# A four-layer graph network in one kernel: the values' fourth round alone, tables loaded in groups, and the adjacency turned in its first reading

## The chip, the cores and the metric

The kernel runs on one core of a Trainium2 chip. The metric is the device time of one launch in microseconds. Five engines work side by side, each on its own list of instructions: TensorE (PE, its weight loads as PEld), VectorE (DVE), ScalarE (ACT), GpSimd (POOL) and SyncE (SP), which here only starts transfers. They wait for each other by semaphores.

## The reference

A graph of N = 2708 nodes with 128 features, and a dense adjacency matrix of zeros and ones in float32. Four layers, each with a residual and a layer norm behind it:

```python
# layer 0: adj_n @ x @ W + b, relu
a_hat = adj + eye;  d = rsqrt(sum(a_hat, axis=-1))
h = relu(((a_hat * d[:, None] * d[None, :]) @ x) @ W + b)
# layer 1: attention of a graph attention network, with adj.T as mask
# layer 2: h = 8 features per head, 128 heads of n x n
q = (x @ Wq.T).reshape(d, n, h); k, v alike
a = einsum('dnh,dmh->dnm', q, k) * scale + adj + adj
out = einsum('dnm,dmh->dnh', softmax(a, axis=2), v)
out.reshape(n, h * d) @ Wo.T
# layer 3: relu(A_norm @ (H @ W.T + b))
# after each: x = layernorm(x + layer(x))
```

The weight of the time is in layer 2: 128 heads, each a softmax over a full 2708 x 2708 matrix, to which the adjacency is added twice before the exponential.

## The kernel before

Nodes are cut into T = 22 tiles of 128 (the last has 20), and columns into NB = 6 blocks of 512 (the last has 148).

**Layer 0.** The adjacency is read once for the row sums (`rs_in`, four tiles of rows per block; VectorE sums them, L1285). Then it is read again block by block (`load_adj`); TensorE turns it in pieces of 128 x 128 (L680) into a ring of four buffers, ScalarE and VectorE copy the turned pieces out in alternation (L1010, L1317), TensorE multiplies each with the scaled features (L668), and SyncE stores each to `adj_t` in memory, 256 KB at a time (L425). The layer norm runs over all 22 tiles at once behind the last block. Layer 3 reads `adj_t` back, six blocks of 22 pieces, and has the same product (L979) with a norm by group of four tiles.

**Layer 2.** The columns of the softmax's queries are taken in six blocks: four *wide* ones (`MAIN`: 4 tiles of 128, w = 512) and two *narrow* ones (`REST`: 3 tiles of 110, w = 330). In each block all 128 heads run, one after the other: 512 wide and 256 narrow heads. A head has 11 units (`unit`, L820) of two key tiles each. In a unit TensorE makes two logit matmuls (L815). An even unit starts from the adjacency, which ScalarE has copied into PSUM beforehand (`seed`, L1097, from `adj_turned`); an odd one gets it on one side by transposes (L837, from `adj_natural`) and on the other by VectorE's addition (L1440). ScalarE takes the exponential (L1119). The values are multiplied in six rounds of four 32-column matmuls (`values`, L847), round 5 at half width; `rounds_at` says behind which unit each stands: round 0 at unit 3, 1 at 5, 2 at 7, and rounds 3 and 4 together at unit 10; round 5 comes at unit 0 of the next head (`old_rounds`), and ScalarE then copies the sums out (`keep_sums`, L1107). Between the units stand the scores (L810: 24 in a wide head, 18 in a narrow one) of the head after next, of which VectorE takes the maxima (L1423) with `adj_rows`, the rows of the adjacency. `spread` deals the scores to the units. Two heads are the body of a loop (`two_heads`, `pipeline`).

**Change of block.** `adj_rows`, `adj_turned` and `adj_natural` hold the block's share of the adjacency. SyncE loads the rows (`load_rows`, L496) behind the old block's last maximum (`part_done`), and all 17 transfers of the two tables (`load_tables`, L499) when ScalarE has drained at the end of the old block (`tables_free`); TensorE, VectorE and ScalarE each wait for all 17 on one semaphore (`tables_in`).

The order of the work is written out by hand; no planner sets it. SyncE issues all transfers from one queue, in the order of `step`.

Of the kernel before, what the change touches and what calls it, by code (L numbers as in the profile page):

```python
# [23 lines left out]
ALU = mybir.AluOpType  # L24
# [3 lines left out]
P = 128  # L28
# [36 lines left out]
def program(nc, x, adj, w0, b0, w1, att_src, att_dst, wq, wk, wv, wo, w3, b3, ident_in, out):  # L65
    ctx = ExitStack()
    with ctx:
# [65 lines left out]
        aT = ring[:, 0:4 * BW].rearrange("p (r n) -> p r n", r=4)  # L133
# [9 lines left out]
        for name, size in SIZES:  # L143
# [18 lines left out]
        wraw = work[:, 0:3 * 1024].rearrange("p (w t f) -> p w t f", w=3, t=HD)  # L162
        wo_raw = work[:, 3072:4096]
        w1_raw = work[:, 4096:4224]
        w3_raw = work[:, 4224:4352]
# [7 lines left out]
        late = arena[:, BIG_W + W_AT:BIG_W + MEM_W + RING_W]  # L173
        TURNED_W = T * BW
        turned_block = [late[:, 0:TURNED_W].rearrange("p (c n) -> p c n", c=T),
                        bigf[:, 0:TURNED_W].rearrange("p (c n) -> p c n", c=T)]
# [19 lines left out]
        rs_in = [sem(f"rs_in{j}") for j in range(2)]  # L196
# [3 lines left out]
        gp = {}  # L200
        for L in (0,):
            gp[L] = dict(adj=[sem(f"g{L}_adj_in{j}") for j in range(2)], y=sem(f"g{L}_y_ready"),
                         tr=sem(f"g{L}_turned"), act=sem(f"g{L}_kept_by_act"), dve=sem(f"g{L}_kept_by_dve"),
                         mm=sem(f"g{L}_chunk_done"), g=sem(f"g{L}_product_ready"), gs=sem(f"g{L}_product_kept"),
                         out=sem(f"g{L}_tile_out"), z=sem(f"g{L}_tile_taken"))
# [17 lines left out]
        turned_out = [sem(f"turned_out{r}") for r in range(4)]  # L223
        at_clear = sem("at_clear")
        rows_in = [sem(f"rows_in{t}") for t in range(BT)]
        tables_in, tables_free = sem("tables_in"), sem("tables_free")
# [21 lines left out]
        turned_in = [sem(f"turned_in{j}") for j in range(2)]  # L248
        l3_made, l3_kept, l3_turned, l3_taken = sem("l3_made"), sem("l3_kept"), sem("l3_turned"), sem("l3_taken")
# [29 lines left out]
        TABLES = 17  # L279

        def block_number(kind, b):

            return b if kind is MAIN else MAIN.blocks + b

# [62 lines left out]
        def old_rounds(before, u):  # L347

            return (ROUNDS - 1,) if u == 0 else ()
# [9 lines left out]
        def kept_turned(c):  # L359

            return c < T
# [1221 lines left out]
```

## Time and profile before

| | us |
|---|---|
| median of 3 runs | 14487.93 (14487.86 to 14506.92) |
| profiled execution | 14484.62 |
| its span | 14482.8 |
| TensorE busy | 13404.9 (93%) |
| TensorE's weight loads | 5763.1 (40%) |
| VectorE busy | 12402.5 (86%) |
| ScalarE busy | 12329.7 (85%) |
| GpSimd busy | 4835.2 (33%) |

The busy time of an engine is the sum over its instructions, and says nothing about what they wait for. Weight loads lie beside matmuls. PEclk is TensorE's granted clock as a share of full speed. The costliest groups on the page are VectorE's maxima (16896 of 621 ns), the exponentials (8448 of 916 ns), the scores (16893 of 361 ns), the logits (16896 of 357 ns), the seeds (4608 of 927 ns) and the values (36864, 4018.4 us in all).

### The profile page before, as it was taken

How to read it: one execution, taken by the hardware profiler on the slowest of the kernel's cores; microseconds unless marked ns; L12 is line 12 of the kernel's file. 1: busy time of each engine (PE TensorE's matmuls, PEld its weight loads, DVE VectorE, ACT ScalarE, POOL GpSimd, SP SyncE). 2: the span in 40 equal slices, each digit the busy share in tenths (PEclk: the TensorE clock that was granted, in tenths of full speed). 3: DMA queues.
4: the chain of work that ended last, by engine and by line, in shares of the span. 5: the costliest groups of instructions: out<-in, count | busy, mean ns of one | idle time of the engine just before them, and what ended most of it. 6: DMA issues, size and time to landing. Idle time of an engine off the chain costs nothing. (4 is left out here: it accounts for less than half of the span.)

```text
span 14482.8 us, 289919 instructions
## 1 busy us (share of the span) xinstructions
PE 13404.9 (93%) x87490; PEld 5763.1 (40%) x87490; DVE 12402.5 (86%) x39688; ACT 12329.7 (85%) x14237; POOL 4835.2 (33%) x9237
## 2 busy tenths in 40 slices
PE   5889999999999998999999899999989999899998
PEld 3333333333333333333333333333334444444445
DVE  3778888888888887888888788888879999799995
ACT  1679999988999998999999899999989999799994
POOL 0023333333333333333333333333333333333331
PEclk8889999999999999999999999999999999999999
DMA  6442222232222222222222222222223233323334
GB/s 270 162 113 60 60 60 60 59 72 68 55 54 55 54 55 80 55 55 55 55 55 55 80 55 55 55 55 54 54 73 74 74 74 74 83 74 74 74 74 142
DMA packets 1185411, 1071.50 MB, mean 74 GB/s; under 512 B 723066, under 2 KB 1019018, under 8 KB 1175786
## 3 DMA queue, kind: packets, MB, share of 16 engines
q1 hardware_dynamic: 1185318, 1070.34, 28.7%
q8 instruction: 48, 0.79, 0.0%
q14 instruction: 45, 0.37, 0.0%
HBM read 974.25 MB, written 107.16 MB: 75 GB/s over the span
## 5 line engine op out<-in xcount | busy, mean ns | idle before, releaser
L1423 DVE CUSTOM_DVE_ANT_0 arena<-psP,arena 128x452 f32<-128x452 f32 (+3 forms) x16896 | 9861.3, 621 | 1522.7 <-PE psP L810 1373.8
L1119 ACT ACTIVATE arena<-psS 128x1024 f32<-128x1024 f32 (+1 forms) x8448 | 7650.7, 916 | 1211.2 <-PE psS L815 1037.8
L815 PE MATMUL psS<-arena 75*128 75x512 bf16 (+1 forms) x16896 | 5289.3, 357 | 490.8 <-ACT psS L1097 464.7
L810 PE MATMUL psP<-arena 72*128 72x452 bf16 (+1 forms) x16893 | 5397.1, 361 | 297.3 <-DVE part_max L1423 284.7
L1097 ACT ACTIVATE psS<-arena 128x1024 f32<-128x1024 f32 (+1 forms) x4608 | 4271.9, 927 | 291.8 <-DMA arena<-adj_t 145.7
L847 PE MATMUL psO<-arena 128*32 128x512 f32 (+4 forms) x36864 | 4018.4, 523 | 0.0
L810 PEld LDWEIGHTS psP<-arena 72*128 72x128 bf16 (+1 forms) x16893 | 1748.5, 106 | 4019.8 <-DVE part_max L1423 2404.1
L1242 POOL TENSOR_TENSOR arena<-arena 9x512 f32<-9x512 f32 (+1 forms) x2304 | 2626.5, 1140 | 184.1
L1440 DVE TENSOR_TENSOR psS<-psS,arena 128x512 f32<-128x512 f32 (+1 forms) x3840 | 2425.8, 632 | 89.2 <-PE psS L815 89.0
L815 PEld LDWEIGHTS psS<-arena 75*128 75x128 bf16 x16896 | 1566.8, 99 | 1824.4 <-ACT psS L1097 1162.1
L837 PE MATMUL psS<-ident,arena 128*128 128x128 f32 (+1 forms) x14080 | 2122.6, 269 | 0.0
L837 PEld LDWEIGHTS psS<-ident,arena 128*128 128x128 f32 (+1 forms) x14080 | 1782.0, 141 | 471.8 <-issue 8.1
L1240 POOL COPY arena<-arena 9x512 f32<-9x512 f32 (+1 forms) x2304 | 1272.7, 552 | 1426.3 <-ACT arena L1107 628.1
L847 PEld LDWEIGHTS psO<-arena 128*32 128x32 f32 x36864 | 805.6, 108 | 1794.1 <-issue 1565.0
L1217 POOL COPY arena<-arena 128x168 f32<-128x168 f32 x768 | 249.1, 324 | 3675.8 <-DMA arena<-v_tiles 3675.8
L1423 DVE DVE_READ_ACCUMULATOR2_ANT part_max<- 128x1 f32 (+1 forms) x16896 | 1398.9, 83 | 0.0
L1223 POOL CAST cut_parts<-neg_max 128x4 bf16<-128x4 f32 x768 | 141.8, 185 | 3212.5 <-DVE neg_max L1430 3211.3
L1107 ACT ACTIVATE arena<-psO 128x512 f32<-128x512 f32 (+1 forms) x768 | 406.1, 529 | 1.4 <-ACTq L1106 1.3
L1195 POOL MEMSET arena<- 128x108 bf16 (+6 forms) x12 | 8.4, 698 | 752.8 <-DVE arena L1387 571.1
L1010 ACT ACTIVATE arena<-psS 128x512 f32<-128x512 f32 (+1 forms) x66 | 37.1, 562 | 164.0 <-PE psS L680 111.8
L1229 POOL TENSOR_TENSOR cut_parts<-cut_rest,cut_parts 128x4 bf16<-128x4 f32 x768 | 154.4, 201 | 61.3
L1225 POOL TENSOR_TENSOR cut_rest<-neg_max,cut_parts 128x4 f32<-128x4 f32 x768 | 154.0, 201 | 62.0
(131 smaller groups left out, 2589.5 us busy)
## 6 DMA issues: line engine op xcount, KB each, us to landing
arena<-k_parts SPq DMA_DIRECT2D x1536, 380.8 KB
arena<-q_parts SPq DMA_DIRECT2D x3072, 24.0 KB
arena<-v_tiles SPq DMA_DIRECT2D x768, 88.0 KB, 3.0
arena<-in_adj SPq DMA_DIRECT2D x20, 2708.0 KB, 12.8
arena<-in_adj SPq DMA_DIRECT2D x38, 1354.0 KB, 8.6
adj_t<-arena SPq DMA_DIRECT2D x105, 256.0 KB, 2.0
arena<-q_parts SPq DMA_DIRECT2D x1536, 15.5 KB
arena<-adj_t SPq DMA_DIRECT2D x15, 1536.0 KB
```

The costliest lines, as they stand in the source:

```text
L810: pe.matmul(psP[0:r, c % 3, 0:w], q_max[s.j][0:KQ, t * P:t * P + r], k_max[s.j][0:KQ, cc * CW:cc * CW + w], start=True, stop=True).then_in ...
L815: return pe.matmul(psS[:, pair(s.j, u) + x, 0:kind.w].rearrange("p (t n) -> p t n", t=kind.nt), k_exp[s.j][0:KQ + 3, c * P:(c + 1) * P], q ...
L837: pe.matmul(psS[:, pair(s.j, u), t * r:(t + 1) * r], adj_natural[0:r, t, u // 2, :], ident[0:r, 0:r], start=(t == 0), stop=False, is_trans ...
L847: mm = pe.matmul(psO[32 * g:32 * g + 32, n0:n1], vpad[s.j][:, c, :], probs[:, c // 2, c % 2, n0:n1], start=(rnd == 0), stop=last, skip_gro ...
L1097: act.activation(psS[:, slot:slot + 2, 0:w], adj_turned[:, seed_at(u):seed_at(u) + 2, 0:w], ACT.Copy)\
L1107: act.activation(obuf[s.j][:, 0:s.kind.w], psO[:, 0:s.kind.w], ACT.Copy).then_inc(o_kept, 1)
L1119: act.activation(probs[:, u, :, 0:w], psS[:, slot:slot + 2, 0:w], ACT.Exp, scale=2.0)\
L1217: pool.tensor_copy(vpad[s.j][:, 0:T - 1, 0:HD], vraw[s.j][:, 0:T - 1, :])
L1240: pool.tensor_copy(moved_sums, o[32 * g:32 * g + HD + 1, 0:w]).then_inc(fold_step, 1)
L1242: ins = pool.tensor_tensor(sums, sums, moved_sums, ALU.add)
L1423: dve.tensor_tensor_reduce(junk[0:r, c % 3, 0:w], psP[0:r, c % 3, 0:w], adj_rows[0:r, t, cc * CW:cc * CW + w], 1.0, LOWEST, ALU.add, ALU.m ...
L1440: dve.tensor_tensor(psS[:, bank, 0:w], psS[:, bank, 0:w], adj_turned[:, add_at(u), 0:w], ALU.add)\
```

## The change

Four things change.

1. In wide heads round 3 stands at unit 9, between two scores, and round 4 alone at unit 10.
2. In narrow heads the rounds run in pairs: (0,1) at unit 5, (2,3) at unit 9, (4,5) at unit 1 of the next head; the sums are copied out at its unit 2.
3. At a change of block a tile of rows is loaded when its last maximum of the old block is taken (`rows_left`), and the tables come in six groups, each on its own semaphore, group e when value round e of the old block's last head is done (`tables_left`); only the sixth waits for ScalarE's drain. The engines wait for a group where they first use it. For this the last-but-one pair of heads is taken out of the loop.
4. In layer 0 the adjacency is read once: four buffers of one row tile each, VectorE sums the tile while TensorE turns it; ScalarE alone keeps the turned pieces in two block buffers, each stored to `adj_t` when full, in five transfers. The product then takes the blocks in the order 4, 5, 0, 1, 2, 3: the first two are still there, the other four are loaded again. Layers 0 and 3 share the product and the norm by group.

```diff
         def old_rounds(before, u):
-            return (ROUNDS - 1,) if u == 0 else ()
+            if before.kind is MAIN:
+                return (ROUNDS - 1,) if u == 0 else ()
+            return (ROUNDS - 2, ROUNDS - 1) if u == 1 else ()
         def rounds_at(s, u):
-            return {3: (0,), 5: (1,), 7: (2,), 10: (3, 4)}.get(u, ())
+            if s.kind is MAIN:
+                return {3: (0,), 5: (1,), 7: (2,), 9: (3,), 10: (4,)}.get(u, ())
+            return {5: (0, 1), 9: (2, 3)}.get(u, ())
...
-                with eng.Fori(1, LAST) as k:
+                with eng.Fori(1, LAST - 1) as k:
                     body(Step(kind, b, k - 1, 1), heads_of(kind, b, k), heads_of(kind, b, k + 1), None)
+                body(Step(kind, b, LAST - 2, 1), heads_of(kind, b, LAST - 1), heads_of(kind, b, LAST), None)
...
+        def wait_tables(eng, s, u):
+            e = u // 2
+            eng.wait_ge(tables_in[e], TABLES[e] * (block_number(s.kind, s.b) + 1))
+            settle(eng)
...
+            for n in range(T):
+                if n + NAT < T:
+                    sp.wait_ge(tile_turned, GROUPS * (n + 1))
+                    sp.wait_ge(rs_done, n + 1)
+                    load_natural(n + NAT)
+                if n % BT == BT - 1 or n == T - 1:
+                    sp.wait_ge(tile_kept, GROUPS * (n + 1))
+                    store_turned(n // BT)
+            for j in range(2):
+                sp.wait_ge(turned_out[j], 80 * (NB // 2))
+            for i in range(2, NB):
+                sp.wait_ge(sums_made[0], i - 1)
+                for part in range(4):
+                    load_turned(0, i, part)
...
-                if rows_of_next:
-                    sp.wait_ge(part_done, s.number + 2)
-                    settle(sp)
-                    load_rows(rows_of_next, [0])
                 if n1:
                     maxima_out(n1)
-                if rows_of_next:
-                    load_rows(rows_of_next, [1])
                 if n3:
                     load_max(n3)
+                if rows_of_next:
+                    early = s.kind.nt - 1
+                    if rows_of_next.kind.nt > early:
+                        sp.wait_ge(part_done, s.number + 2)
+                        settle(sp)
+                        load_rows(rows_of_next, [early])
...
+                if after:
+                    for t in range(min(kind.nt - 1, ahead[0].kind.nt)):
+                        sp.wait_ge(rows_left, rows_left_until(kind, b) + t + 1)
+                        settle(sp)
+                        load_rows(ahead[0], [t])
...
                 if after:
+                    for e in range(5):
+                        sp.wait_ge(tables_left, 5 * block_number(kind, b) + e + 1)
+                        settle(sp)
+                        load_tables(ahead[0], e)
                     sp.wait_ge(tables_free, block_number(kind, b) + 1)
                     settle(sp)
-                    load_tables(ahead[0])
+                    load_tables(ahead[0], 5)
...
-                        if u == 0 and before:
+                        if u == (0 if s.kind is MAIN else 2) and before:
                             act.wait_ge(pv_rounds, ROUNDS * turn + ROUNDS)
                             keep_sums(before)
-                        if u == UNITS - 2 and n1 and not (turn == 1 and after):
+                        if u == UNITS - 2 and n1:
                             act.wait_ge(exp_done[s.j], u + 1)
+                            if turn == 1 and after:
+                                wait_tables(act, n1, 0)
                             seed(n1, 0)
...
                 if after:
                     act.drain().then_inc(tables_free, 1)
-                    act.wait_ge(tables_in, 16 * TABLES * (block_number(*after) + 1))
-                    seed(then[0], 0)
...
+                if leaving and cc == NC - 1 and t < s.kind.nt - 1:
+                    dve.drain().then_inc(rows_left, 1)
```

How the instructions stand now, from the order of the two programs. First TensorE from the odd unit 9 of a wide head to its last score. L810 is a score, L815 a logit, L847 a matmul of the values; in the changed kernel these are L859, L864 and L898. Before:

```order
L815 MATMUL psS<-arena 128x512
L810 MATMUL psP<-arena 128x452 x2
L815 MATMUL psS<-arena 128x512 x2
L810 MATMUL psP<-arena 128x452
L847 MATMUL psO<-arena 32x512 x8
L810 MATMUL psP<-arena 128x448
```

After:

```order
L864 MATMUL psS<-arena 128x512
L859 MATMUL psP<-arena 128x452
L898 MATMUL psO<-arena 32x512 x4
L859 MATMUL psP<-arena 128x452
L864 MATMUL psS<-arena 128x512 x2
L859 MATMUL psP<-arena 128x452
L898 MATMUL psO<-arena 32x512 x4
L859 MATMUL psP<-arena 128x448
```

Round 3 has moved in front of the logits of unit 10, between two scores; round 4 stays where both were.

Next TensorE in a narrow head from its unit 8 on to the half round. Before:

```order
L810 MATMUL psP<-arena 110x452 x2
L815 MATMUL psS<-arena 128x330 x2
L810 MATMUL psP<-arena 110x448
L847 MATMUL psO<-arena 32x330 x8
L815 MATMUL psS<-arena 128x330 x2
L810 MATMUL psP<-arena 110x452 x2
L847 MATMUL psO<-arena 32x166
L847 MATMUL psO<-arena 32x164
```

After:

```order
L859 MATMUL psP<-arena 110x452
L898 MATMUL psO<-arena 32x330 x8
L859 MATMUL psP<-arena 110x452
L864 MATMUL psS<-arena 128x330 x2
L859 MATMUL psP<-arena 110x448
L864 MATMUL psS<-arena 128x330 x2
L859 MATMUL psP<-arena 110x452 x2
L864 MATMUL psS<-arena 128x330
L888 MATMUL psS<-ident,arena 128x110 x3
L864 MATMUL psS<-arena 128x330
L859 MATMUL psP<-arena 110x452
L898 MATMUL psO<-arena 32x330 x4
```

The pair (2,3) stands at unit 9 and no round at unit 10; the round that ends this piece is round 4, at unit 1 of the next head, with the half round right behind it.

Last SyncE at the change between two wide blocks, the first of the old block's last two heads. `in_adj` with 128x2708 is one tile of rows. Before:

```order
L496 DMA arena<-in_adj 128x2708
L521 DMA max_rows<-cut_turned 128x32
L496 DMA arena<-in_adj 128x2708
L465 DMA arena<-q_parts 24x512 x3
L469 DMA arena<-k_parts 72x1x2708
L475 DMA arena<-q_parts 24x512 x3
L479 DMA arena<-k_parts 72x1x2708
L527 DMA arena<-max_rows 3x16x32
L496 DMA arena<-in_adj 128x2708 x2
```

After:

```order
L542 DMA arena<-in_adj 128x2708 x3
L566 DMA max_rows<-cut_turned 128x32
L511 DMA arena<-q_parts 24x512 x3
L515 DMA arena<-k_parts 72x1x2708
L542 DMA arena<-in_adj 128x2708
L521 DMA arena<-q_parts 24x512 x3
L525 DMA arena<-k_parts 72x1x2708
L572 DMA arena<-max_rows 3x16x32
```

Three tiles of rows now stand ahead of the step, and the fourth behind the first loads of it.

## Rows read from the trace of the kernel before

**Rows 1.** Stages by start:end: length, busy time (instructions), PEclk, DMA share, GB/s.
```profile
0.00:100.70 100.70, 6.78 (x34) 5.58 (x34) 63.85 (x23) 9.15 (x36) 0.55 (x6) 0.74 0.88 347
100.70:353.30 252.60, 186.20 (x836) 114.11 (x837) 72.84 (x104) 40.90 (x74) 0.00 (x0) 0.86 0.65 248
...
3303.00:5713.00 2410.00, 2286.88 (x14366) 907.66 (x14365) 2139.59 (x6926) 2188.62 (x2269) 861.90 (x1511) 1.00 0.22 55
5713.00:5809.00 96.00, 65.19 (x352) 24.55 (x351) 53.47 (x171) 53.71 (x56) 20.70 (x38) 0.80 0.47 149
...
10779.00:12456.00 1677.00, 1615.69 (x12877) 812.74 (x12875) 1543.35 (x5373) 1512.71 (x2252) 645.96 (x1500) 1.00 0.30 74
```

**Rows 2.** Timeline, end of a wide head: start, length, engine, line [idle before].
```profile
3029.70 0.35 PE L810 MATMUL psP<-arena 72*128 72x452 bf16 x1
...
3030.98 0.36 PE L810 MATMUL psP<-arena 72*128 72x448 bf16 x1
...
3032.88 0.55 PE L810 MATMUL psP<-arena 72*128 72x452 bf16 x2
...
3033.84 1.01 ACT L1119 ACTIVATE arena<-psS 128x1024 f32<-128x1024 f32 x1
...
3033.96 0.60 PE L815 MATMUL psS<-arena 75*128 75x512 bf16 x2 [0.53 <-ACT psS L1097]
...
3034.40 0.36 PE L810 MATMUL psP<-arena 72*128 72x452 bf16 x1
...
3034.68 1.92 PE L847 MATMUL psO<-arena 128*32 128x512 f32 x16
...
3036.54 0.36 PE L810 MATMUL psP<-arena 72*128 72x448 bf16 x1
...
3037.44 1.02 ACT L1119 ACTIVATE arena<-psS 128x1024 f32<-128x1024 f32 x1 [0.59 <-PE psS L815]
```

**Rows 3.** Timeline of ScalarE, wide block: the copy that closes a head.
```profile
4011.83 0.58 ACT L1107 ACTIVATE arena<-psO 128x512 f32<-128x512 f32 x1
...
4050.08 0.58 ACT L1107 ACTIVATE arena<-psO 128x512 f32<-128x512 f32 x1
```

**Rows 4.** The same over the second change of block, with its longest wait.
```profile
5675.64 0.58 ACT L1107 ACTIVATE arena<-psO 128x512 f32<-128x512 f32 x1
...
5784.23 1.03 ACT L1097 ACTIVATE psS<-arena 128x1024 f32<-128x1024 f32 x1 [18.84 <-DMA arena<-adj_t]
...
5827.40 0.58 ACT L1107 ACTIVATE arena<-psO 128x512 f32<-128x512 f32 x1
```

**Rows 5.** Waits from 3200 to 12,600 us: total, times, longest.
```profile
ACT psS L1097 <- DMA arena<-adj_t: 85.2, 5, 18.8
DVE arena L1423 <- DMA arena<-in_adj: 84.3, 14, 8.9
```

**Rows 6.** Timeline of one narrow head.
```profile
11999.77 0.43 ACT L1107 ACTIVATE arena<-psO 128x330 f32<-128x330 f32 x1
...
12001.72 0.76 PE L847 MATMUL psO<-arena 128*32 128x330 f32 x8
...
12002.42 0.40 PE L810 MATMUL psP<-arena 72*110 72x452 bf16 x1
...
12009.96 1.32 PE L847 MATMUL psO<-arena 128*32 128x330 f32 x16
...
12011.21 0.45 PE L815 MATMUL psS<-arena 75*128 75x330 bf16 x2
...
12013.18 0.43 ACT L1107 ACTIVATE arena<-psO 128x330 f32<-128x330 f32 x1
```

**Rows 7.** Timeline of layer 0's first matmuls and of layer 3.
```profile
38.96 1.33 PE L654 MATMUL psS<-ident,arena 128*128 128x128 f32 x5 [38.96 <-DMA adst<-in_L_gnn_att_dst]
...
14364.64 20.73 PE L979 MATMUL psS<-arena 128*128 128x512 f32 x44
...
14458.25 0.69 DVE L1506 TENSOR_TENSOR xn<-arena,stat 128x512 f32<-128x512 f32 x1
```

More of the change, by code:

```diff
@@ L457, in _ @@
                 sp.wait_ge(pj_out[j], stores_of(j))
-            for r in range(4):
-                sp.wait_ge(turned_out[r], 16 * turned_stores(NB * T + r))
             sp.wait_ge(at_clear, CLEARED)
@@ L589, in _ @@
             tile_values(0, 0)
-            load_tables(s0)
+            for e in range(6):
+                load_tables(s0, e)
             maxima_out(s0)
@@ L636, in _ @@
             for b in range(2, NB):
-                sp.wait_ge(l3_made, b - 1)
-                for piece in range(4):
-                    load_turned(b, piece)
+                sp.wait_ge(sums_made[3], b - 1)
+                for part in range(4):
+                    load_turned(3, b, part)
                 store_group(b - 2)
@@ L712, in turn_features @@
                     mm.then_inc(xt_turned, 1)
-            product(0, [(w_kept, len(w_jobs()))])
+            product(0, [gs[:, j, :] for j in range(2)])
             turn_features(0)
@@ L887, in two_heads @@
                         for rnd in rounds_at(s, u):
-                            if rnd == ROUNDS - 2:
+                            if u == UNITS - 1:
                                 pe.wait_ge(exp_done[s.j], UNITS - 1)
-                            values(s, rnd)
+                            values(s, rnd, turn == 1 and after)
                         for n, c in here[early:]:
@@ L1024, in keep_features @@
                     act.activation(xT[:, q * BW:q * BW + w], psS[:, q % 4, 0:w], ACT.Copy).then_inc(xt_kept, 1)
-            product(0)
-            norm(0)
+            for n in range(T):
+                for g in range(GROUPS):
+                    keep_turned(n, g)
+            act.wait_ge(deg, 1)
+            act.activation(stat[:, 1, :], stat[:, 0, :], ACT.Sqrt).then_inc(deg, 1)
+            product(0, [gs[:, j, :] for j in range(2)], 0)
             keep_features(0)
@@ L1038, in _ @@
             act.wait_ge(ad_kept, NB)
-            for r in range(4):
-                act.wait_ge(turned_out[r], 16 * turned_stores(NB * T + r))
             def make_relu(s):
@@ L1064, in _ @@
             keep_reciprocals(1)
-            norm(1)
+            norm(0)
             keep_features(1)
@@ L1389, in _ @@
             dve.wait_ge(gz_added, NB)
-            norm(1)
+            norm(0)
             for t in range(T):
@@ L1473, in two_heads @@
                             n += 1
-                            largest(*jobs[x], n, after and jobs[x][0] is then[0])
+                            largest(*jobs[x], n, after and jobs[x][0] is then[0], rows_leave(s))
                             if x == len(jobs) - 1:
```

466 lines of the change are left out of this document (208 added, 258 removed).

## The prediction

> **What bounds the kernel now.** I read the table of stages first, then one head of a wide block on the timeline, the same for a narrow block, the waits, the block changes and last the two graph-convolution layers. Layer 2 fills all but the first 0.8 and the last 0.3 milliseconds. Inside a wide block TensorE is busy 2286.88 of 2410 us, ScalarE 2188.62, VectorE 2139.59 [rows 1]: three engines within 7% of each other, so what one head loses, it loses in short waits of the one for the other. Around a change of block the share of all three falls (65.19, 53.71 and 53.47 of 96 us), and so does the granted clock (0.80) [rows 1]. Layer 0 takes the first 353.3 us, in two passes over the adjacency: 347 GB/s at a share of 0.88 while the row sums are made, and 248 GB/s at 0.65 in the turning pass [rows 1].
>
> A wide head takes 19.13 us on average: two heads lie between 4011.83 and 4050.08 [rows 3]. The waits of one head sit at its end. There TensorE stands 0.53 us for the seed of unit 10, then runs rounds 3 and 4 of the values as one piece of 16 matmuls, and the first exponential of the next head then waits 0.59 us for its logits [rows 2].
>
> **Wide blocks: round 3 alone at unit 9.** A single round pushes the next score back: score 3029.70, next score 3030.98, so 1.28 us where two neighbouring scores stand 0.19 apart (the pair at 3032.88 takes 0.55, one alone 0.36) [rows 2]. A pair of rounds takes 2.14 (3034.40 to 3036.54) [rows 2]. Splitting it costs TensorE 2 x 1.28 - (2.14 + 0.19) = 0.23 us. Against that, the first half moves into the 0.53 us hole. I replace the pieces with their own lengths: score 20 at 3032.88 as now; round 3 behind it; score 21 at 3034.16; logits of unit 10 at 3034.36 in place of 3033.96 (their seed is ready when the wait in the rows ends, at 3033.96); score 22 at 3034.80; round 4 at 3035.08, whose exponential of unit 9 ended at 3033.84 + 1.01 = 3034.85 [rows 2]; last score at 3036.08 in place of 3036.54. The next head's logits, and with them the exponential at 3037.44, come 0.46 us earlier. ScalarE is free at 3037.44 - 0.59 = 3036.85, so 0.13 of its 0.59 us of idleness stays [rows 2]. 512 wide heads x 0.46 = 235 us less. Bounds: the whole idleness goes, 0.59 x 512 = 302 less; nothing returns and the split is paid, 0.23 x 512 = 118 more. I take the placed schedule, which is built from neighbouring rows; it is a bit generous, as no engine is given a wait of its own elsewhere.
>
> The Trainium skill speaks against the split ("TensorEngine Tiling (Array Packing)", Key Properties): "Changing tiling mode (not just tile) drains the TensorE", and the round's 32-column matmuls stand between scores in the full array, so there would be one more pair of changes per head. The trace agrees that there is a charge, the 0.23 us above. If that charge came without the filled hole the change would lose here; this is the first rival.
>
> **Narrow blocks: pairs.** Before, a narrow head has three single rounds, one pair, and the half round: five pieces; after, three: (0,1), (2,3) and, in the next head, (4,5). A single round holds the next instruction for 0.70 us (12001.72 to 12002.42), a pair 1.25 (12009.96 to 12011.21) [rows 6]. Each merge thus frees 0.15 us of TensorE directly and about 0.09 of score spacing, 0.24 in all, two merges 0.48 us per head. But a head is 13.41 us long (11999.77 to 12013.18) [rows 6], and in the table of stages all three engines run at 90 to 96% [rows 1]: while a pair runs, no logits are made, and ScalarE, whose units take about 1.1 us, runs dry for one more stretch at units 5 and 9. Laying the pieces of the new order by hand I get 13.35 to 13.40 us, plus about 0.12 at every second head, where the loop turns (an estimate of mine, worth 31 us in all and no more than the bounds below). I take +0.08, so 256 x 0.08 = 20 us more. Bounds: 0.48 freed, 123 less; two stretches of 0.25 and no gain, 0.5 x 256 = 128 more.
>
> **Changes of block.** Now: rows are loaded behind the last maximum of the old block, and VectorE waits 84.3 us in 14 waits for them; all 17 table transfers go out after ScalarE has drained, and ScalarE waits 85.2 us in 5 waits, 18.8 at the longest [rows 5]. Across the second change six heads take 5827.40 - 5675.64 = 151.76 us [rows 4] against 6 x 19.13 = 114.8, an excess of 37.0. The other four, read in the same way from the same instruction (narrow heads against 13.41), give 34.9, 36.6, 48.4 and 50.3: 207.2 us in all. This is more than the 169.5 us of the two waits, since the engines lose their overlap and TensorE its full clock (0.80 in the wide change, [rows 1]).
> After: a row tile is loaded as soon as its last chunk of the old block is through VectorE, about four units ahead of use in the wide blocks, and VectorE never waited more than 8.9 us for one [rows 5] even with the load issued late. Table group e goes out when value round e of the last head is done, one to two units ahead of ten; only group 5 still waits for the drain, and it is needed at unit 10, some 17 us later. ScalarE's wait of 18.84 us [rows 4] goes. What is late next is SyncE's queue: the table groups stand behind the last steps' loads of q, k and values. In wide blocks I leave 2 us per change; into the first narrow block 4, as 13.4 us of head give less cover; between the narrow ones 11, since there I read SyncE's issues of a step as ending 11 us into a head of 13.4, so that group 0 would land 2 to 3 us late and row tile 0 about 2, with TensorE at half clock behind it. Sum 21; gain 207 - 21 = 186. Bounds: 207, and 186 - 90 = 96 if the tables come as late as now by half of 18 us per change and two narrow changes in full. Behind the new waits for a group stand ScalarE's seeds and VectorE's adds, so a late group stops all three.
>
> **Layer 0.** Before, it ends for us at 353.30, when the stage ends [rows 1]. After: four tiles (5.5 MB) land as the first ones did, at about 17 us; weights behind them. Before, they stood behind 11.1 MB and were there at 38.96 [rows 7]; 5.5 MB less at the stage's full rate (347/0.88 = 394 GB/s) is 14 us earlier, 25; then 6 to 7 us of turning weights. So tiles are turned from about 34, and the buffers hold back the fifth load to 39. From there 18 tiles read (25 MB at 394) and four blocks stored (22.2 MB at 248/0.65 = 381) take 63 + 58 = 121 us: the last tile is there at 160, turned at 165, y0 at 167. A product block is 20.73 us for 44 matmuls [rows 7]; four wide and the short one (6.5), as the others repeat: 188, 194.5; then the first reload of a block, which can only start once a buffer is free at 188, takes up to 20 us (in layer 3 the same reload never stopped the products), 208; four more blocks 291; the last tiles and one group norm, 5.2 us to its last step at 14458.25 plus 0.69 and the copies [rows 7], 300. Gain 53 us. Bounds: the turning pass gets no faster than TensorE at half clock and the reloads run at 195 GB/s, 28 us per block: gain 15; all at full rate without the hole, gain 75.
>
> **The rest.** The first block's tables: the first head waits for the maxima, not for tables, so 0. Rounds 4 and 5 of the last head at the very end: under 2 us, 0. Layer 3 keeps its loads and blocks; four small operations for one in a group, about 0.5 us at the end.
>
> Sum against the profiled execution's 14484.62 us: -235 + 20 - 186 - 53 = -454, so 14030.6. That execution lies 3.3 under the median of the runs, so **14034 us**.
>
> **Rivals.**
> Split without return: in wide blocks the wait moves on to ScalarE or VectorE, and 0.23 is paid. For it: three engines within 7%. Against: 0.59 of ScalarE's idleness is named by the row. 14034 + 235 + 118 = 14387; half way, 14210.
> Narrow pairs starve ScalarE by 0.5 a head: 14034 - 20 + 128 = 14142. For it: 90% busy engines without slack. Against: each merge frees TensorE.
> Tables or rows still late: SyncE's single queue. 14034 + 90 = 14124. For it: steps and table loads share the queue. Against: about ten microseconds of lead in the wide ones.
> Slower: the split in the wide blocks costs more than the rest gives. One mechanism: round 3 at unit 9 delays logits 10 by 0.40 us, the exponential of unit 10 slips past the seed of the next head, and every unit of the next head follows it. The other parts give 219 us, so it decides from 219/512 = 0.43 us per head on, and is slower by 0.2% from 0.49. At 0.6 us a head the time is 14034 + 235 + 307 = 14576. Against: that is more than twice the charge the rows show, and unit 10's exponential is queued behind a seed already.
>
> **How the numbers follow.** My forecast 0.66; split without or with half its return 0.13; narrow pairs 0.09; late tables 0.09; slower 0.03. The forecast's own range is 13950 to 14110 (0.1 us in a wide head is 51 us); with the neighbours I give 13940 to 14175, which leaves out some of the first rival and the last. A measurement of this kernel can tell 0.2% (29 us) from nothing. Faster 0.96, within 0.2% 0.01, slower 0.03.
>
> **What would show it.** On the changed kernel's timeline a wide head near 18.67 us (two in 37.3), with the 0.59 us wait of ScalarE down to about 0.1 and two rounds 1.28 us apart; a narrow head near 13.5; no wait of ScalarE or VectorE over 5 us for a transfer except between the narrow blocks; the turned features at about 300 us. If the wide head is still 19.1, or the changes keep more than 10 us each, the prediction is wrong.

## The result and the profile after

The changed kernel takes 14093.86 us in the median (14090.43 to 14102.0, 4 runs), the kernel before 14487.9. The ratio is 0.9726, with a 95% interval of 0.9709 to 0.9743: 394 us less, where 454 were forecast. The profiled execution has a span of 14100.1 us, 382.7 under the span before, and the accounts below are made against these two spans.

The page's line of busy times, kernel after. It answers to the table ahead of the prediction:

```profile
PE 13411.9 (95%) x87490; PEld 5732.1 (41%) x87490; DVE 12462.4 (88%) x39683; ACT 12318.1 (87%) x14308; POOL 4830.1 (34%) x9238
```

The engines do the same work (TensorE 13404.9 before, 13411.9 now) in less time. What has gone is waiting. The stages of the kernel after, from the table of stretches, with the columns of [rows 1] (layer 0 in three pieces, the second wide block, two pieces of its end, the two narrow blocks' middle):

```profile
0.00:40.00 40.00, 13.10 (x87) 11.54 (x88) 11.89 (x4) 13.58 (x48) 1.01 (x7) 1.00 0.71 256
40.00:160.00 120.00, 55.92 (x400) 51.69 (x400) 50.01 (x17) 52.35 (x111) 0.00 (x0) 0.72 1.03 391
160.00:302.00 142.00, 120.95 (x387) 61.29 (x385) 37.36 (x79) 8.87 (x24) 0.00 (x0) 0.91 0.65 234
...
3233.00:5500.00 2267.00, 2211.91 (x13839) 861.16 (x13837) 2083.39 (x6680) 2109.28 (x2186) 830.24 (x1458) 1.00 0.22 56
5530.00:5550.00 20.00, 15.01 (x93) 5.60 (x91) 14.95 (x50) 14.81 (x16) 6.80 (x12) 1.00 0.77 235
5550.00:5560.00 10.00, 9.54 (x36) 4.21 (x40) 5.68 (x18) 6.11 (x7) 4.96 (x6) 0.51 0.69 212
10440.00:12040.00 1600.00, 1522.59 (x12065) 774.09 (x12064) 1452.04 (x5040) 1403.34 (x2111) 609.10 (x1406) 1.00 0.30 72
```

In the wide block TensorE is now busy 2211.91 of 2267 us, 97.6%, in place of 94.9% [rows 1]. In layer 0 the transfers run at a share of 1.03 and 391 GB/s through the whole turning (40 to 160 us). The two pieces 5530 to 5560 show that one change of block still hurts: the clock is at 0.51 behind it.

A head is closed by ScalarE's copy (L1140 now). Taking all 768 of these copies from the timeline, I get the accounts of the whole change:

| | before | after | difference | forecast |
|---|---|---|---|---|
| first copy (layers 0 and 1, start of layer 2) | 837.8 | 785.7 | -52.1 | -53 |
| a wide head, mean | 19.136 | 18.677 | -0.46 x 512 = -235 | -235 |
| a narrow head, mean | 13.416 | 13.657 | +0.241 x 256 = +62 | +20 |
| five changes of block, over their heads | 199.9 | 40.6 | -159.3 | -186 |
| from the last copy to the end | 227.9 | 229.0 | +1 | 0 |
| sum | | | -383 | -454 |

(The rest to the span's -382.7 is rounding and heads that are in none of the rows. Over a change is the time of the six heads around it, the old block's last three and the new one's first three, less three mean heads of each block. The means are of 120 heads of a block.)

The end of a wide head, kernel after, timeline: start, length, engine and line, idle time before. These answer to [rows 2]:

```profile
3656.59 1.07 PE L898 MATMUL psO<-arena 128*32 128x512 f32 x8
...
3657.59 0.36 PE L859 MATMUL psP<-arena 72*128 72x452 bf16 x1
...
3657.79 0.60 PE L864 MATMUL psS<-arena 75*128 75x512 bf16 x2
...
3658.50 0.16 PEld L898 LDWEIGHTS psO<-arena 128*32 128x32 f32 x8 [0.40 <-ACT arena L1152]
3658.51 1.06 PE L898 MATMUL psO<-arena 128*32 128x512 f32 x8
...
3659.26 2.16 ACT L1152 ACTIVATE arena<-psS 128x1024 f32<-128x1024 f32 x2
...
3659.50 0.36 PE L859 MATMUL psP<-arena 72*128 72x448 bf16 x1
...
3659.70 0.60 PE L864 MATMUL psS<-arena 75*128 75x512 bf16 x2
```

Round 3 stands at 3656.59, the next score 1.00 us on, logits of unit 10 at 3657.79, then round 4. It does not wait for the seed any more. TensorE's weight load waits 0.40 us for the exponential of unit 9 instead, but beside matmuls. The two exponentials (the last of this head, the first of the next) stand as one row of 2.16 us, where they were 1.01 and 1.02 with 0.59 between them: about 0.1 us is left. Two heads, from the same timeline of ScalarE; between these two rows lie 37.35 us, where 38.25 lay in [rows 3]:

```profile
3662.42 0.58 ACT L1140 ACTIVATE arena<-psO 128x512 f32<-128x512 f32 x1
...
3699.77 0.58 ACT L1140 ACTIVATE arena<-psO 128x512 f32<-128x512 f32 x1
```

The waits of VectorE and ScalarE for transfers from 3000 to 12,500 us, kernel after, beside [rows 5]: total, times, longest.

```profile
DVE arena L1451 <- DMA arena<-in_adj: 18.7, 8, 5.4
...
ACT psS L1130 <- DMA arena<-in_adj: 5.0, 5, 2.9
```

84.3 us have become 18.7, and 85.2 have become 5.0.

Layer 0, timeline of TensorE, kernel after: first matmul, first product, first product from a reloaded block, turned features:

```profile
26.44 7.05 PE L697 MATMUL psS<-ident,arena 128*128 128x128 f32 x34 [26.44 <-DMA adst<-in_L_gnn_att_dst]
...
169.03 21.88 PE L742 MATMUL psS<-arena 128*128 128x512 f32 x44 [5.84 <-DVE arena L1377]
...
210.69 6.76 PE L742 MATMUL psS<-arena 128*128 128x512 f32 x10 [11.32 <-DMA arena<-adj_t]
...
305.22 4.95 PE L760 MATMUL psS<-ident,xn 128*128 128x128 f32 x22 [6.42 <-DVE xn L1371]
```

The weights are there at 26.44, in place of 38.96 [rows 7]; the features are turned at 305.22, in place of 353.30.

### The profile page after: what moved, and what is told of

Its sections match the earlier page's. It is cut to its first block and busy times, and to the rows that moved or that the text cites. A ratio compares the mean times of both kernels' runs of the same rounds, so it can differ in the third digit from the quotient of the medians.

```text
span 14100.1 us, 289877 instructions
## 1 busy us (share of the span) xinstructions
PE 13411.9 (95%) x87490; PEld 5732.1 (41%) x87490; DVE 12462.4 (88%) x39683; ACT 12318.1 (87%) x14308; POOL 4830.1 (34%) x9238
## 5 line engine op out<-in xcount | busy, mean ns | idle before, releaser
L1451 DVE CUSTOM_DVE_ANT_0 arena<-psP,arena 128x452 f32<-128x452 f32 (+3 forms) x16896 | 9979.4, 622 | 1155.3 <-PE psP L859 1008.2
L859 PE MATMUL psP<-arena 72*128 72x452 bf16 (+1 forms) x16893 | 5521.1, 362 | 265.6 <-DVE part_max L1451 240.1
L864 PE MATMUL psS<-arena 75*128 75x512 bf16 (+1 forms) x16896 | 5272.2, 356 | 176.4 <-ACT psS L1130 120.2
L898 PE MATMUL psO<-arena 128*32 128x512 f32 (+4 forms) x36864 | 4008.3, 522 | 1.4 <-ACT arena L1152 1.2
L859 PEld LDWEIGHTS psP<-arena 72*128 72x128 bf16 (+1 forms) x16893 | 1737.9, 105 | 4408.0 <-DVE part_max L1451 3414.3
L864 PEld LDWEIGHTS psS<-arena 75*128 75x128 bf16 x16896 | 1596.2, 99 | 1262.1 <-ACT psS L1130 393.4
L898 PEld LDWEIGHTS psO<-arena 128*32 128x32 f32 x36864 | 805.3, 108 | 1680.3 <-issue 1057.6
L1140 ACT ACTIVATE arena<-psO 128x512 f32<-128x512 f32 (+1 forms) x768 | 405.9, 529 | 1.3 <-ACTq L1139 1.3
L742 PE MATMUL psS<-arena 128*128 128x512 f32 (+2 forms) x528 | 212.3, 557 | 17.2 <-DMA arena<-adj_t 11.3
```

Of the source, the lines that this page charges most:

```text
L742: pe.matmul(psS[:, i % 2, 0:cols_of(b)], y[0:r, c, :], turned_block[i % 2][0:r, c, 0:cols_of(b)], start=(c == 0), stop=False, skip_group_c ...
L859: pe.matmul(psP[0:r, c % 3, 0:w], q_max[s.j][0:KQ, t * P:t * P + r], k_max[s.j][0:KQ, cc * CW:cc * CW + w], start=True, stop=True).then_in ...
L864: return pe.matmul(psS[:, pair(s.j, u) + x, 0:kind.w].rearrange("p (t n) -> p t n", t=kind.nt), k_exp[s.j][0:KQ + 3, c * P:(c + 1) * P], q ...
L898: mm = pe.matmul(psO[32 * g:32 * g + 32, n0:n1], vpad[s.j][:, c, :], probs[:, c // 2, c % 2, n0:n1], start=(rnd == 0), stop=last, skip_gro ...
L1140: act.activation(obuf[s.j][:, 0:s.kind.w], psO[:, 0:s.kind.w], ACT.Copy).then_inc(o_kept, 1)
L1451: dve.tensor_tensor_reduce(junk[0:r, c % 3, 0:w], psP[0:r, c % 3, 0:w], adj_rows[0:r, t, cc * CW:cc * CW + w], 1.0, LOWEST, ALU.add, ALU.m ...
```

## The experiments

All are the changed kernel (14093.9 us) with one thing altered, the last two with two. Heads are means over 120 of a block, in the profiled run. "Kernel 3" below is that of experiment 3.

**1. Wide rounds together again** (`wide_pair_at_10`)

```diff
-                return {3: (0,), 5: (1,), 7: (2,), 9: (3,), 10: (4,)}.get(u, ())
+                return {3: (0,), 5: (1,), 7: (2,), 10: (3, 4)}.get(u, ())
...
-                            if u == UNITS - 1:
+                            if rnd == ROUNDS - 2:
```

(The second line keeps TensorE's wait for the exponential of unit 9 ahead of round 4 alone.)

> The changed kernel (14093.9 us) with the wide heads' rounds 3 and 4 together at unit 10 again, all else as changed. Theory A (round 3 at unit 9 fills TensorE's wait for the seed, worth 0.46 us a wide head): the wide head goes back from 18.67 to 19.13 us, 512 heads, so 14094 + 233 = about 14327 us. Theory B (the gain of the wide heads came from elsewhere, as the loads and the unrolled loop): under 14150 us.

Measured: 14333.02 us, ratio to before 0.9889 (0.9873 to 0.9906); the wide head 19.13 to 19.14. The whole 0.46 us goes back with this one edit, and 239 us with it. Theory B falls.

**2. Wide rounds split, but not into the wait** (`wide_split_at_10`)

```diff
-                return {3: (0,), 5: (1,), 7: (2,), 9: (3,), 10: (4,)}.get(u, ())
+                return {3: (0,), 5: (1,), 7: (2,), 10: (3, 4)}.get(u, ())
...
+                        if u == UNITS - 1 and s.kind is MAIN:
+                            values(s, ROUNDS - 3, turn == 1 and after)
                         for n, c in here[0:early]:
                             score(n, c, freed)
...
                             if u == UNITS - 1:
                                 pe.wait_ge(exp_done[s.j], UNITS - 1)
+                                if rnd == ROUNDS - 3:
+                                    continue
                             values(s, rnd, turn == 1 and after)
```

> The changed kernel, with round 3 of the wide heads at unit 10 too, but ahead of that unit's first score, and round 4 behind it: the two are split, yet no round stands in the wait for the seed of unit 10. Theory A (the hole is what pays; a split by itself costs 0.23 us): the wide head at 19.13 + 0.23 = 19.36 us, 14094 + 233 + 118 = about 14445 us. Theory C (the two halves pay because a shorter piece keeps ScalarE fed, wherever it stands): 18.7 to 18.9 us a head, 14100 to 14200 us.

Measured: 14455.48 us, ratio 0.9975 (0.9965 to 0.9986); the wide head 19.37 to 19.39, against 19.13 with the pair: 0.24 to 0.25, 122 us in all. The timeline of this kernel:

```profile
3937.61 0.60 PE L864 MATMUL psS<-arena 75*128 75x512 bf16 x2 [0.54 <-ACT psS L1134]
...
3938.15 1.07 PE L898 MATMUL psO<-arena 128*32 128x512 f32 x8
...
3939.14 0.36 PE L859 MATMUL psP<-arena 72*128 72x452 bf16 x1
...
3939.44 1.06 PE L898 MATMUL psO<-arena 128*32 128x512 f32 x8
...
3940.44 0.36 PE L859 MATMUL psP<-arena 72*128 72x448 bf16 x1
...
3941.34 1.02 ACT L1156 ACTIVATE arena<-psS 128x1024 f32<-128x1024 f32 x1 [0.84 <-PE psS L864]
```

The logits of unit 10 still wait 0.54 us for the seed, the two rounds follow at 3938.15 and 3939.44, the last score comes 0.25 us later behind the logits than with the pair, and ScalarE's wait has grown from 0.59 to 0.84 us. So the split costs what the rows of before gave it (0.23), and the place pays 0.7.

**3. Narrow rounds as before** (`narrow_as_before`)

```diff
-            return {5: (0, 1), 9: (2, 3)}.get(u, ())
+            return {3: (0,), 5: (1,), 7: (2,), 10: (3, 4)}.get(u, ())
...
-                        early = 2 if u == 0 and s.kind is MAIN else 1
+                        early = 2 if u == 0 else 1
...
-                        if u == (0 if s.kind is MAIN else 2) and before:
+                        if u == 0 and before:
```

(with round 5 at unit 0 again. `early` is the number of scores that stand at unit 0 ahead of the old head's round; the changed kernel has one in a narrow head, this one two, as before.)

> The changed kernel with the narrow heads' rounds where they were before (0, 1, 2 alone at units 3, 5, 7, 3 and 4 together at 10, round 5 at unit 0 of the next head, sums copied at its unit 0). Theory A (pairs cost, since no logits are made for 1.3 us and ScalarE runs dry): the narrow head back from 13.65 to 13.41, 256 heads, 14094 - 61 = about 14033 us. Theory D (the narrow heads are longer for another reason, such as the waits at the turn of the loop or the loads): 14080 to 14100 us.

Measured: 14042.25 us, ratio 0.9689 (0.9673 to 0.9706); the narrow head 13.42. Theory A's number holds: the new narrow order costs 52 us between medians, 62 by the heads. The edit takes back all pairs at once, and does not say which of them costs; the rows do, in the next section.

**4. Narrow rounds as the wide ones** (`narrow_as_wide`): all alone at 3, 5, 7, 9 and 10, and round 5 at unit 0 of the next head, with `early` and the copy of the sums as in kernel 3.

> The changed kernel with the wide order in the narrow heads too: all rounds alone, at units 3, 5, 7, 9 and 10. If filling the wait for unit 10's seed (0.42 us here) pays in the narrow heads as in the wide: 13.41 - 0.2 to 0.3 = about 13.15 us a head, 14094 - 128 = about 13966 us. If every further piece costs its 0.24 us and ScalarE and VectorE (12.1 and 12.4 us busy of 13.4) set the end: 13.4 to 13.65, 14033 to 14094 us.

Measured: 14027.85 us (14004.05 to 14063.06), ratio 0.968 (0.966 to 0.9699); narrow heads 13.26 to 13.28. The same step that pays 0.46 in a wide head pays 0.15 here. That lies between the two expectations (a gain of 0.2 to 0.3, or none). ScalarE's timeline says why: before, the first exponential of a head waited 0.39 to 0.41 us for its logits; here it waits 0.1 us in the one head of the loop, but still 0.40 in the other, the first behind the turn of the loop, so the place pays in every second head only. The time is less low than the heads alone would make it: the gain by heads over kernel 3 is 38 us, that of the medians 14. The fifth change of block took 55 us over its heads in the profiled run (25 in kernel 3); see the last section.

**5. Only the last pair kept** (`narrow_last_pair`): rounds 0 to 3 alone at units 5, 6, 7 and 9; (4,5) at unit 1 of the next head.

> The changed kernel with narrow heads whose rounds 0 to 3 stand alone, at units 5, 6, 7 and 9, while (4,5) stay together at unit 1 of the next head. It tells apart what lengthens the narrow head from 13.41 to 13.65 us. If the pairs in the middle do it: about 13.3 us a head, 14094 - 90 = about 14004 us. If the pair at unit 1, with the copy of the sums behind it and the turn of the loop next to it, does it: 13.6 to 13.8 us a head, 14080 to 14130 us.

Measured: 14196.08 us, ratio 0.9794 (0.9779 to 0.9809); the narrow head 14.06. Worse than both readings. This kernel also crowds three rounds into units 5 to 7, so the 0.4 us by which the head grew are not the price of unpairing. ScalarE's timeline keeps them apart. Around the three crowded rounds it waits 0.17, 0.48 and 0.60 us in each head, 1.25 in all; behind (4,5) at unit 1 it waits 0.55 us in one head of the loop and 0.46 in the other, about as in the changed kernel (0.44 and 0.68). So the pair at unit 1 costs a wait of its own, and the test says nothing of the pairs in the middle.

**6. The block loop written out** (`blocks_unrolled`)

```diff
-            with eng.Fori(1, MAIN.blocks - 1) as b:
+            for b in range(1, MAIN.blocks):
                 block_of(MAIN, b, Step(MAIN, b - 1, LAST, 1))
-            block_of(MAIN, MAIN.blocks - 1, Step(MAIN, MAIN.blocks - 2, LAST, 1))
```

> The changed kernel with the loop over the second and third wide block (on all engines but SyncE) written out. In the changed kernel the second change of block, the one that is that loop's turn, holds TensorE's sequencer for 5 us while the tables are on their way, and half clock follows: 24.3 and about 24 us for two heads of 18.67, in every variant so far. Theory E (the loop's turn fetches code behind the table loads): without the turn the second change costs as the first and third, under 2 us, so 14094 - 10 = about 14084 us. Theory F (it is the data, the maxima or q and k, that come late there): the second change stays at about 12 us over, 14094 us.

Measured: 14113.98 us, ratio 0.9738 (0.9725 to 0.9751), 20 us more, not 10 less. The heads say why. The second change costs nothing over its heads (-0.2 us in place of 11.7), as theory E wants. But the narrow heads went from 13.65 and 13.66 to 13.76 and 13.79. Nothing in their order of instructions differs, only where they lie in the program. Two things make up the growth. At the turn of the inner loop ScalarE's wait is 0.80 us where it was 0.68, once in two heads, 0.12 x 128 = 15 us; no other wait of ScalarE in the pair of heads changed. And eight single heads, 24 to 30 heads apart, take 15.3 us, 1.6 over, 13 us in all; in one of them the granted clock is 0.51 from 12,392 to 12,394.7 us, though TensorE is busy all the while. What starts these is not shown.

```profile
11426.91 1.33 ACT L1151 ACTIVATE arena<-psS 128x660 f32<-128x660 f32 x2 [0.81 <-DVE psS L1471]
```

**7. Rows loaded late again** (`rows_late`): the tiles of rows at their old places behind the last maximum.

> The changed kernel with the rows of the next block loaded as before: all behind the old block's last maximum, at the same places between the other loads. Theory G (the rows' early issue saves what VectorE waited, 84 us of waits before): 14094 + 70 to 85 = 14164 to 14180 us, with waits of VectorE of 3 to 9 us back. Rival (the early tables did it all, the rows being hidden behind them): within 15 us of 14094.

Measured: 14172.07 us, ratio 0.9779 (0.9764 to 0.9794), 78 us more. VectorE's waits for rows in this kernel, total, times, longest:

```profile
DVE arena L1448 <- DMA arena<-in_adj: 87.8, 15, 9.5
```

That is the 84.3 us of [rows 5] come back. Theory G.

**8. Table groups let go late** (`tables_late`)

```diff
                 if after:
+                    sp.wait_ge(tables_left, 5 * block_number(kind, b) + (5 if kind is MAIN else 4))
+                    settle(sp)
                     for e in range(5):
```

> The changed kernel with all table groups let go only when the last value round of the old block's last head that can be waited for is done (round 4; round 3 in the narrow blocks); the groups and their semaphores stay, and so do the rows. Theory H (the early issue is what saves): ScalarE waits some 8 to 12 us for the first group at each of five changes, and half clock adds some: 14094 + 50 to 90 = 14144 to 14184 us. Theory I (the split into groups with own semaphores saves, since the first one lands soon): 14094 + 15 to 40 = 14109 to 14134 us.

Measured: 14130.76 us, ratio 0.9749 (0.9734 to 0.9764), 37 us more. ScalarE's waits for tables in this kernel:

```profile
ACT psS L1132 <- DMA arena<-in_adj: 38.2, 8, 9.0
```

Before, they were 85.2 us, 18.8 at the longest [rows 5]; with groups that go late they are 38.2 and 9.0. The first table transfer does go about as late as it did: at the second change it is issued 2.7 us after the start of the exponential of unit 9, in the kernel before 2.2 us after it, in the changed kernel 4.5 us ahead of it. So of the 80 us of waits that went, 47 were saved by waiting for a group and not for all, and 33 by sending early: theory I, at the upper end of its range. In time, the changes cost 64 us over their heads here, 41 in the changed kernel.

**9. No block kept in layer 0** (`none_resident`): the product in the order 0 to 5, all six blocks loaded again.

> The changed kernel with layer 0's product in the order 0 to 5 and every block loaded again from memory, none used from where it was turned. The product then starts when the stores are out (about 175 us) and a block of 5.5 MB is back (15 us more), 190 in place of 169, but the 11 us wait for the first reload goes, and the short block comes last: about 190 + 5 x 21 + 6.5 + 9 = 311 us for the turned features in place of 305, so 14094 + 6 = 14100 us. If the two blocks kept in place were worth their whole 7.2 MB of reading: 14094 + 20.

Measured: 14109.55 us, ratio 0.9733 (0.9718 to 0.9748), 16 us more. First product and turned features in this kernel:

```profile
196.23 22.12 PE L743 MATMUL psS<-arena 128*128 128x512 f32 x44 [32.84 <-DMA arena<-adj_t]
...
316.50 4.95 PE L761 MATMUL psS<-ident,xn 128*128 128x128 f32 x22 [4.29 <-DVE xn L1372]
```

The product starts at 196.23 in place of 169.03, and the features are turned 11.3 us later, where 6 were expected: the first reload took 6 us longer than I had allowed, right behind the stores. The blocks kept in place are worth 11 us of the gain in layer 0, out of 52. No run separates the rest, the pass that is gone, the earlier weights and the stores in five transfers.

**10 and 11. The two together** (`wide_and_unrolled`, `before_and_unrolled`): the narrow orders of kernels 4 and 3 with the block loop written out.

> All rounds alone in the narrow heads too (13.26 us a head there, 14028 us) and the block loop written out (which took 12 us out of the second change but made narrow heads 0.12 us longer). If the longer narrow heads go with the pair at unit 1 next to the loop's turn: 14028 - 12 = about 14016 us. If they come from where the code lies: 14028 - 12 + 30 = 14046 us.

> The narrow heads' rounds as before (13.42 us a head, 14042 us) and the block loop written out. By the first reading 14042 - 12 = about 14030 us, with narrow heads of 13.42; by the second 14060 us.

Measured: 14003.94 us (13989.26 to 14025.48), ratio 0.966 (0.9647 to 0.9673); and 14026.42 us (14019.39 to 14050.92), ratio 0.9675 (0.9662 to 0.9688). The narrow heads are 13.27 to 13.29 and 13.42 to 13.44, so the growth of kernel 6 does not come with these orders. It goes with the changed narrow order, and in kernel 6 the wait that grew is the one at unit 1 behind the turn of the loop; in these two ScalarE has the copy of the sums at unit 0, and no wait there. The written-out loop did not make every second change free: it costs 0.7 us over its heads in kernel 10, but 5.4 in kernel 11, where ScalarE waits 2.16 us for a table. `wide_and_unrolled` is the fastest kernel of this study, 90 us under the changed one.

## Why the prediction was right, and where it was off

All four terms of the sum had the right sign, and two of them were off in size, both to the slower side (42 and 27 us). They did not make up for each other: the account of the profiled executions is 71 us short of the forecast, the medians are 60 short (the profiled execution is the slowest of the four), and the time came out near the slow end of the range of 13950 to 14110.

**Wide blocks: right in mechanism and size.** -235 forecast, -235 by the heads. Round 3 did go into the wait for the seed, the head came down by the forecast 0.46, and kernels 1 and 2 separate the parts: the hole pays, the split by itself costs 0.24 against the forecast 0.23. The prediction names a rule of the Trainium skill ("TensorEngine Tiling (Array Packing)", Key Properties), that a change of tiling mode drains TensorE. Kernel 2 agrees that one more pair of changes has a price; that the price is the drain was not tested apart. The rival in which nothing returns is kernel 2, which came out at 14455 where the rival had 14387: its wide heads are nearly as the rival had them (19.38 against 19.36), and most of the 68 us are the narrow heads' and the changes' two misses.

**Narrow blocks: the term was mis-sized, +20 forecast, +62 measured.** The step that failed is "Each merge thus frees 0.15 us of TensorE directly and about 0.09 of score spacing", together with the two stretches at units 5 and 9 in which ScalarE was to run dry. Nothing was freed in sum, and the dry stretches are elsewhere. A hundred narrow heads before, and a hundred after, in the table of stretches:

```profile
11000.30:12341.30 1341.00, 1291.95 (x10299) 650.13 (x10299) 1235.07 (x4299) 1209.62 (x1800) 516.75 (x1200) 1.00 0.30 74
```

and

```profile
10600.00:11965.00 1365.00, 1299.24 (x10300) 660.51 (x10300) 1238.75 (x4301) 1197.01 (x1801) 520.02 (x1200) 1.00 0.30 72
```

TensorE's busy time is 12.92 us a head before and 12.99 after; ScalarE's work got shorter by 0.13 us, and its idle time longer by 0.37. Where it is idle stands in its timeline. First one head before: the waits behind round 0, behind round 2 and behind the pair (3,4).

```profile
12003.13 0.72 ACT L1119 ACTIVATE arena<-psS 128x660 f32<-128x660 f32 x1 [0.31 <-PE psS L815]
...
12007.85 0.72 ACT L1119 ACTIVATE arena<-psS 128x660 f32<-128x660 f32 x1 [0.33 <-PE psS L815]
...
12011.76 0.72 ACT L1119 ACTIVATE arena<-psS 128x660 f32<-128x660 f32 x1 [0.39 <-PE psS L815]
```

Then the two heads of one turn of the loop after. The first two rows are around the pair (0,1) at unit 5, the third is behind (4,5) at unit 1; then the second head, again (0,1), and VectorE and ScalarE at its (4,5), where the loop turns:

```profile
11386.17 0.72 ACT L1152 ACTIVATE arena<-psS 128x660 f32<-128x660 f32 x1 [0.31 <-DVE psS L1472]
11387.44 0.72 ACT L1152 ACTIVATE arena<-psS 128x660 f32<-128x660 f32 x1 [0.55 <-PE psS L864]
...
11395.77 0.72 ACT L1152 ACTIVATE arena<-psS 128x660 f32<-128x660 f32 x1 [0.44 <-PE psS L864]
...
11400.96 0.72 ACT L1152 ACTIVATE arena<-psS 128x660 f32<-128x660 f32 x1 [0.72 <-PE psS L864]
...
11407.57 0.63 DVE L1451 CUSTOM_DVE_ANT_0 arena<-psP,arena 110x452 f32<-110x452 f32 x1 [0.51 <-issue]
...
11408.73 1.33 ACT L1152 ACTIVATE arena<-psS 128x660 f32<-128x660 f32 x2 [0.68 <-DVE psS L1472]
```

The waits named before come to 1.03 us a head, those after to 1.30 and 1.40. The pair (2,3) at unit 9 costs ScalarE only about 0.1, less than the stretch that was laid there. Around the pair (0,1) it waits 0.7 to 0.9, where rounds 0 and 1 alone left 0.31 and 0.08, and behind the pair (4,5) at unit 1, for which the prediction laid no stretch, 0.44 or 0.68. Before, ScalarE had the copy of the sums (0.43 us) to do near this place; the new order moved it to unit 2. The turn of the loop is not what lengthens the heads: the wait there is 0.24 us longer than in the other head, once in two heads, the place that the prediction named with 0.12, and the head without the turn is the longer one of the two, 13.73 against 13.57 us. The shares of the pairs are read from the rows; no run alters one pair alone, and that the missing copy opens the wait at unit 1 is not shown. The bound of 128 held.

**Changes of block: -159 in place of -186.** First, the 207 us of excess counted the change from wide to narrow against the wrong mix of heads (48.4, where the three last wide and three first narrow heads give 42.1); over six heads the five changes cost 199.9. Second, the first, third and fourth change kept 1.3, 0.0 and 3.7 us, where 2, 2 and 4 were allowed. Third, the second change kept 11.7 and the fifth 23.9, where 2 and 11 were allowed. The fifth is the place that was named, only dearer, with a clock of 0.61 between 12,070 and 12,100 us. The second was not foreseen. Timeline, kernel after:

```profile
5544.93 0.36 PE L859 MATMUL psP<-arena 72*128 72x448 bf16 x1
...
5550.46 1.01 PE L864 MATMUL psS<-arena 75*128 75x512 bf16 x2 [5.17 <-PEq L925]
...
5551.58 1.02 ACT L1152 ACTIVATE arena<-psS 128x1024 f32<-128x1024 f32 x1 [5.59 <-PE psS L864]
```

L328 is the loop over blocks. Its branch on TensorE's sequencer, durations in ns as least, median and largest of its two executions, in the changed kernel and, as L307, in the kernel before:

```profile
L328 PEldq COMPARE_BRANCH  x2: 83/2898/5713, 5544.3 to 7947.2; - x2
...
L307 PEldq COMPARE_BRANCH  x2: 76/146/215, 5784.3 to 8268.8; - x2
```

So TensorE stands on the branch itself, 5.71 us from 5544.3 on, while the transfers fill the DMA engines (357 GB/s at a share of 1.05 from 5540 to 5550, the tables of the next block). ScalarE, VectorE and GpSimd take the same turn in 0.04 to 0.06 us. Behind it TensorE runs at half clock for some 15 us. Every kernel that has this loop and the early tables shows such a branch (5.7 to 6.2 us, a head of 24.3 to 24.8 us); with late tables it is 3.65 us, in a head of 28.0. In kernel 6, where the turn is gone, the wait is gone too. In the kernel before, the branch was not hidden by the 18.8 us wait for the tables: it came behind it, at 5784.33, when the loads had landed, and took 0.22 us. The change moved the turn into the middle of the loads.

In the prediction's list, "Table group e goes out when value round e of the last head is done" is right, but the whole saving was put down to the early issue; kernel 8 shows that more than half of it comes from the split into groups. The price of the late-table rival, 90 us, does not follow from the terms it names: half of 18 us in three wide changes and the narrow ones' waits in full (about 15 us each) make 57.

**Layer 0: -48.1 to the turned features, -53 forecast.** Weights at 26.44 (25 forecast), product at 169.03 (167), reload wait until 210.69 (208), features at 305.22 (300). The table's -52.1 has 4 us more, from behind layer 0, for which nothing was forecast: the kernels with the same layer 0 have their first copy between 781.9 and 790.6 us, so these 4 are within what one execution differs from another, and the nearness of -52.1 to -53 is luck.

**The slower rival** needed 0.49 us more in a wide head. Kernel 2 is the nearest to it: even the split in the wrong place cost only 0.24.

**The signs named beforehand.** Two wide heads in 37.35 us (37.3), a wait of 0.1 us left, and no wait for a transfer over 5 us but between the narrow blocks (5.4) came as forecast. A narrow head of 13.66 in place of 13.5 did not, and two of the five changes kept more than 10 us.

## What to carry to other kernels

Put a short piece of an engine's side work into the place where that engine waits anyway, and count the cost of the split apart from the place: here the split cost 0.24 us, and the place paid 0.70. When pieces are merged, ask at each merged piece what the engine that waits for it has to do meanwhile: the three pairs cost ScalarE 0.1, 0.4 to 0.7 and 0.7 to 0.9 us of waiting, and the dearer two stand where it had nothing else left. When loads are moved ahead of the turn of an outer loop, look at the turn: with the loads landed it took 0.22 us here, among them 5.71.

## What was not expected of the hardware

A stretch of half clock can outlast the wait that began it by far. The kernel with all narrow rounds alone, around its fifth change of block, stretches with the columns of [rows 1]:

```profile
11990.00:12020.00 30.00, 26.97 (x212) 13.11 (x210) 24.33 (x84) 25.17 (x38) 12.62 (x29) 1.00 0.44 115
12020.00:12050.00 30.00, 27.66 (x121) 12.09 (x121) 17.77 (x58) 15.62 (x22) 6.89 (x15) 0.50 0.42 107
12050.00:12080.00 30.00, 30.00 (x132) 13.53 (x129) 17.15 (x53) 15.50 (x23) 5.29 (x13) 0.50 0.68 184
12080.00:12120.00 40.00, 40.00 (x183) 17.56 (x181) 23.75 (x76) 22.43 (x32) 10.02 (x24) 0.50 0.12 27
12120.00:12150.00 30.00, 29.68 (x181) 13.30 (x174) 21.58 (x73) 20.05 (x29) 6.07 (x16) 0.73 0.26 65
12150.00:12170.00 20.00, 19.73 (x157) 9.63 (x155) 18.59 (x64) 18.11 (x28) 9.68 (x22) 1.00 0.25 55
```

From 12,020 to 12,120 us the granted clock is 0.50 (the lower of its two levels) though TensorE is busy through all of 12,050 to 12,120 by the records. Four heads took 23 us each in place of 13.3, some 40 us in one change. `wide_and_unrolled` shows the same at the same change (three heads of 22.9 to 23.5), `before_and_unrolled` two heads of 22.7 a few heads behind the fourth change; in the changed kernel the clock was back within 20 to 60 us. The spread of kernel 4's times (59 us between the lowest and the highest run) is of this size. What decides how long it lasts stays open; no run here tells it apart.

The other is the branch of 5.71 us above. That TensorE stands on the branch is shown. That it waits there for the program, which comes through the same DMA engines as the tables, fits (one packet of each of the two instruction queues starts within the wait, at 5547.6 and 5549.8 us, and TensorE goes on at 5550.2), but such packets pass at the other changes too, without a wait, and no run alters this alone.
